# Masking every attention score tile on TensorE instead of a third of them

**Profiler page.** How to read it: one execution, slowest core, us unless ns; L and a number is a source line. 1 busy time by engine, 2 the same in 40 slices (tenths; PEclk the granted TensorE clock), 3 DMA queues, 4 the chain that set the end, 5 groups by cost and what they waited for, 6 DMA issues and landing times.

```text
span 288.4 us, 3831 instructions; the slowest of 8 cores (283.9 to 288.4 us)
## 1 busy us (share of the span) xinstructions
PE 243.1 (84%) x1183; PEld 143.3 (50%) x1183; DVE 243.1 (84%) x444; ACT 129.1 (45%) x228; POOL 169.6 (59%) x118
## 2 busy tenths in 40 slices
PE   7379399989899869856999999989968499968995
PEld 7258277763455345414465655644534156512564
DVE  2561859378998998999999999999999978998843
ACT  1444341245455715561475376334643033548630
POOL 5454560037836991597639964995388636993300
PEclk9999779999999997998799999997999779968999
DMA  7969997005401740260008000844071000100003
GB/s 153 282 89 326 231 231 183 5 0 123 99 2 38 184 148 2 63 155 2 3 9 207 7 0 23 195 143 154 0 174 46 36 3 36 41 36 0 2 0 145
DMA packets 16676, 25.81 MB, mean 89 GB/s; under 512 B 3984, under 2 KB 4240, under 8 KB 16656
## 3 DMA queue, kind: packets, MB, share of 16 engines
q1 hardware_dynamic: 16592, 25.56, 34.9%
q10 hardware_dynamic: 64, 0.02, 0.0%
HBM read 10.75 MB, written 2.10 MB: 45 GB/s over the span
## 4 chain that ended last, share of the span: by engine, by line
PE 46%; DVE 30%; issue 10%; SPq 6%; DMA 3%; ACT 2%; DVEq 0%; ACTq 0%
PE work L943 15%; DVE probs L830 11%; DVE max L781 9%; PE value L1045 8%; PE max L997 7%; PE score L1021 6%; DMA res<-in_adj_dram 3%; SPq L414 3%; PE work L1054 2%; DVE top L781 2%; PE score L1020 2%; DVE mask_q L771 2%; SPq L378 2%; PE max L1039 1%; ACT probs L657 1%
## 5 line engine op out<-in xcount | busy, mean ns | idle before, releaser
L657 ACT ACTIVATE probs<-score 128x512 f32<-128x512 f32 x128 | 73.1, 598 | 66.6 <-PE score L1021 61.1
L781 DVE CUSTOM_DVE_ANT_0 max<-max,mask_q 128x512 f32<-128x512 f32 x128 | 86.1, 707 | 15.0 <-PE max L997 11.8
L830 DVE SCALAR_TENSOR_TENSOR probs<-mask_k,probs 128x512 f32<-128x512 bf16 x85 | 87.2, 1059 | 2.2 <-ACT probs L657 2.2
L530 POOL TENSOR_TENSOR prob_sum<-prob_sum,probs 128x512 f32<-128x512 f32 x49 | 75.4, 1565 | 5.7 <-DVE probs L830 3.1
L523 POOL TENSOR_TENSOR prob_sum<-probs 128x512 f32<-128x512 f32 x28 | 38.0, 1367 | 62.2 <-ACT probs L657 24.0
L997 PE MATMUL max<-stacks 96*128 96x512 f32 x128 | 54.5, 442 | 12.3 <-DVE top L781 12.0
L1021 PE MATMUL score<-stacks 98*128 98x512 f32 x128 | 60.8, 498 | 2.0 <-ACT probs L657 1.8
L1045 PE MATMUL value<-probs,v_sb 128*32 128x512 f32 x256 | 38.5, 676 | 7.4 <-DVE probs L830 7.4
L997 PEld LDWEIGHTS max<-stacks 96*128 96x128 f32 x128 | 25.0, 198 | 35.0 <-DVE top L781 30.8
L1021 PEld LDWEIGHTS score<-stacks 98*128 98x128 f32 x128 | 25.5, 202 | 14.0 <-ACT probs L657 6.4
L1020 PE MATMUL score<-mask_k,identb 128*128 128x512 bf16 x43 | 17.2, 401 | 1.9 <-DMA stacks<-top_lo 1.1
(11 more groups left out here) (143 smaller groups left out, 399.3 us busy)
## 6 DMA issues: line engine op xcount, KB each, us to landing
stacks<-parts SPq DMA_DIRECT2D x84, 128.0 KB, 2.3
x_sb<-in_x_dram SPq DMA_DIRECT2D x12, 256.0 KB, 5.0
stacks<-attn_hi SPq DMA_DIRECT2D x12, 128.0 KB, 3.6
probs<-in_L_gnn_Wq_dram SPq DMA_DIRECT2D x2, 512.0 KB, 8.3
probs<-in_L_gnn_Wk_dram SPq DMA_DIRECT2D x1, 1024.0 KB, 11.8
prob_sum<-in_L_gnn_Wv_dram SPq DMA_DIRECT2D x1, 1024.0 KB, 12.4
res<-in_adj_dram SPq DMA_DIRECT2D x4, 256.0 KB, 9.9
probs<-in_L_gnn_Wo_dram SPq DMA_DIRECT2D x1, 1024.0 KB, 13.4
```

The costliest lines, as they stand in the source:

```text
L530: pool.tensor_tensor(prob_sum[:, j, :], prob_sum[:, j, :], probs[:, s % 2, j, :], ALU.add).then_inc(add_done, 1)
L657: act.activation(probs[:, s % 2, j, :], score_bank[j % 2][:, :], ACT.Exp, scale=SCALE).then_inc(exp_done, 1)
L781: dve.tensor_tensor_reduce(scores[:, :], scores[:, :], mask_q[:, t, :], 1.0, NEG_MAX, ALU.add, ALU.max, top[:, j * T + t:j * T + t + 1]).t ...
L830: dve.scalar_tensor_tensor(probs[:, s % 2, j, :], mask_k[:, s, :], -MASKED_EXP * MASKED, probs[:, s % 2, j, :], ALU.add, ALU.min).then_inc ...
```

**Starting point.**

| | before |
|---|---|
| median time, range of 3 runs | 289.11 us, 288.51 to 289.7 |
| profiled execution, span of the slowest core | 288.4 us |
| TensorE (PE) busy | 243.1 us, 84%, 1183 matmuls |
| VectorE (DVE) busy | 243.1 us, 84% |
| GpSimd (POOL) busy | 169.6 us, 59% |
| ScalarE (ACT) busy | 129.1 us, 45% |
| chain that ended last, by engine | PE 46%, DVE 30%, issue 10%, SPq 6% |
| mean granted TensorE clock of the slowest core | 0.941 |

**Task.**

```python
# x (16, 512, 512) f32, adj (16, 512, 512) int32 of 0 and 1 with ones on the diagonal
# 16 heads of 32; weights 512 x 512, biases 512
h = maximum(layernorm(x), 0)
q, k, v = heads(h @ Wq + bq), heads(h @ Wk + bk), heads(h @ Wv + bv)
scores = einsum('bhqd,bhkd->bhqk', q, k) / sqrt(32)
scores = where(adj[:, None] == 0, -inf, scores)
attn = softmax(scores, axis=-1)
out = einsum('bhqk,bhkd->bhqd', attn, v)
return x + merge_heads(out) @ Wo + bo
```

**Patch.** The table `MASKED_LATER` becomes empty for every group, slot and head. So `score` issues the identity matmul ahead of all 128 score matmuls of a core instead of 43, VectorE's `mask_later` is never called (it was, 85 times), and the waits for `later_masked` fall away, in TensorE's `values`, in GpSimd's `add_tiles`, in VectorE's `add_last_tiles` and in ScalarE's copy of `mask_k`.

```diff
-SOME_LATER, MANY_LATER, MOST_LATER = ([(2, 3), (3,), (3,), (2, 3)], [(1, 2, 3), (3,), (2, 3), (1, 2, 3)],
-                                      [(1, 2, 3)] * 4)
-LAST_LATER = [(0, 1, 2, 3), (0, 1, 2), (0, 1, 2), (0, 1, 2)]
-
-MASKED_LATER = [SOME_LATER, MANY_LATER] + [MOST_LATER] * 4 + [MANY_LATER, LAST_LATER]
-
-
+MASKED_LATER = [[()] * 4] * 8
```

**Forecast.** VectorE, without slack from about 105 us but elastic, was taken as the bound, TensorE as a nearly as tight second. Sum: 289 + 20 (matmuls) - 20 (idle time) - 5 (clock) = 284 us, range 276 to 294.

**After the run.** The edit saved 4.5% of the run time.

The changed kernel took 275.44 us (median of 4 runs, 273.89 to 277.37) where the kernel before, beside it, took 288.81 us: a ratio of 0.9546, interval 0.9499 to 0.9593, so 13.4 us or 4.5% faster. The profiled executions, 272.7 us after and 288.4 us before, differ by 15.7 us. In some executions a part of the cores was granted a lower clock and the program took up to 17 us longer; every time and ratio given here is of the others. The forecast was 284 us with a range down to 276.

A forecast was written before the change was run, and what follows sets the result against it.

The forecast's parts named there:

- VectorE's load was elastic: VectorE, without slack from about 105 us: masking operations average 1059 ns, so its full rows overstate what it must do.
- the removed waits: TensorE's waits for VectorE, 12.0 us ahead of maxima products and 7.4 us ahead of values, plus small gaps: about 20 us go.
- the regained clock: Where TensorE's waits were long its clock was low; a denser TensorE should hold the full clock, estimated at 5 us.
- I count them whole, as TensorE works in order: 85 added identity matmuls in TensorE's stream, 0.23 us each at the full clock, charged in full: 20 us.
- Dense groups: In the dense head groups added matmuls and removed waits cancel; the gain comes from the loose groups.
- Last group: The last head group may lose up to 3 us.
- The strongest way to the other side: TensorE already bounds the dense and last groups, only half the idle time goes: about 294 us; chance of slower 0.27.

**Why the prediction was right on the direction and wrong on the size.**

The forecast was faster, 284 us, range 276 to 294. The kernel took 275.4 us beside 288.8 before: faster, by 13.4 us instead of 5, and 0.6 us outside the range.

**The main cause.** The 85 masking operations kept VectorE's queue full, and GpSimd's additions stretched them (1059 ns on average over a median of 686). The row maxima that free TensorE's banks stood behind them in the queue and came late: TensorE waited 12.0 us for them before and 3.9 us after, and ran at a lower clock around such waits. Leaving those operations out, with the same matmuls on TensorE, is worth 19.0 us (294.4 to 275.4). Putting 85 operations of the same form back into the changed kernel, for which nobody waits, brought it to 303.7 us; 85 operations with one input, which GpSimd doesn't stretch (691 ns on average instead of 1117), only to 281.3 us. The matmuls that replace them cost 5.4 to 6.9 us.

**Right: that VectorE's load was elastic, and that removing it frees TensorE.** The prediction said that an operation of 1059 ns on average overstates what VectorE has to do, and put the removed waits at 20 us and the regained clock at 5 us. The removal measured 20.5 us with no matmuls added (289.0 to 268.5) and 19.0 us with them. The two terms together, 25 us, were 4.5 to 6 us too large. With neither the operations nor the added matmuls, TensorE had the same 1183 matmuls as before, was idle for 29.3 us instead of 45.3 and busy for 236.5 us instead of 243.1: 16.0 us of idle time against the 20 forecast, and 6.6 us of busy time against the 5 for the clock. What the forecast didn't name is the cause of the elasticity, GpSimd's additions.

**Wrong: "I count them whole, as TensorE works in order".** This is the step that failed. 85 matmuls at a distance of 0.23 us make 20 us, and that distance is right: it stands in dense stretches of the traces of both kernels. But the sum charged it everywhere. Measured, the 85 cost 6.9 us on top of a kernel without either way of masking, and 5.4 us on top of the kernel before. In that second case the profiles show where the rest went. TensorE's idle time fell by 9.4 us (45.3 to 35.9), as an engine that works in order still has gaps and a matmul that is ready falls into one. Its busy time rose by 13.0 us and not by 20, while the mean clock rose from 0.941 to 0.957. Issuing the 85 again in the changed kernel cost 12.3 us, as idle time fell only from 23.4 to 20.0 us.

With 6 us in place of 20, and 20 in place of 25, the sum is 289 + 6 - 20 = 275 us. So the forecast was nearer than its terms by luck: the matmuls were 13 to 15 us too dear, and the removal, 4.5 to 6 us too large, made up for a part of that.

**Clock and idle time.** The prediction gave the clock a term of its own. In the third head group TensorE was busy for 24.66 us at a granted clock of 0.89, and afterwards for 22.83 us at 1.00 with more matmuls. Of the two levels, 1.2 and 2.4 GHz, a mean of 0.89 means that 22% of that stretch, 6.8 us of 31.1, ran at the lower one. Over the whole span the same working gives 34 us before (a mean of 0.941 over 288.4 us) and 21 us after (0.961 over 272.7 us). Not all of it was gained where the groups are: ahead of 102.6 us the clock even fell, from 0.97 to 0.93. Work done at half speed takes twice the time, so at most 6.5 us of busy time came back. That is an estimate from the rows. It is a part of why 85 more matmuls raised TensorE's busy time by only 6.2 us, and the rest stays open; 18 of the matmuls are missing from the record.

By the Trainium skill, "TensorE: Matmul & The Clock Gate", section "HAM oscillation — how this bites in real kernels", waiting gaps between bursts of matmuls throttle the array again. Most rows of the kernel before agree: the groups with 5.5 to 6.4 us of idle time in some 30 had 0.89 to 0.94, and the densest, with 0.4 us in 25.3, had 1.00. The share of idle time alone doesn't decide it, though: the first part of the last group had 0.83 with 2.4 us in 20.0, and the tail 1.00 with 3.3 us in 14.9.

**Dense groups, right in kind and too mild.** The prediction had added matmuls and removed waits cancel there. The two dense groups grew from 58.8 to 63.9 us. Part of that was a new wait: one Newton correction on VectorE (`newton`, for the reciprocal of the softmax denominator; a median of 0.75 us) took 6.79 us while GpSimd worked without a pause, and TensorE then waited 3.9 us for a maximum. It stands on all 8 cores of the changed kernel (6.77 to 6.79 us); in the kernel before the longest took 1.73 us. In the run with the masking operations cut to 16 columns it took at most 1.78 us, and that kernel was 2.5 us faster than the changed one, by two runs; no run took this wait out alone.

**Last group, wrong.** "May lose up to 3 us": from its first exponential to the end it went from 34.9 to 32.2 us. VectorE's share of its first part fell from 17.57 to 5.51 us, and the clock rose from 0.83 to 1.00.

**The strongest way to the other side did not occur.** It supposed that only half of the 20 us of idle time that the forecast removes goes and the matmuls are paid in full, 294 us. Idle time fell by 16.0 us without the added matmuls and by 21.9 us with them, and the matmuls cost 5.4 to 6.9 us, not 20.

**What was not the cause.** The waits for masked tiles, 7.4 us of TensorE's ahead of the values and 19.0 us of GpSimd's in the trace before, looked like part of the gain. With every such wait kept and the operations cut to 16 columns the kernel took 272.6 and 273.2 us, no slower than the changed one, though GpSimd still waited 17.4 us. And operations that nobody waits for brought the loss back. So the waits cost nothing by themselves that these runs show; what they cost together with long operations was not taken apart.

**What to carry to other kernels.**

Price an addition to an engine by the idle time that it can fall into and not by its distance in a dense stretch alone; the two bounds are nothing and the full distance, and a run with both the old and the new work in place gives the number. Before moving work between two engines, compare the mean and the median of its operations. Here a mean of 1059 ns over a median of 686 was the sign that another engine stretched them, and taking them away gave back more than their own length: 85 of 686 ns are 58 us, while VectorE's busy time fell by 72.1 us and GpSimd's by 17.6. Afterwards look for the longest operation of each kind, as the new order can hold a wait of its own. An engine at 84% busy on average with a queue in front of another engine's banks can be the bottleneck even where nobody waits for its results.

**What the runs showed of the hardware.**

- VectorE's 128x512 operation with two SBUF inputs took 0.69 us alone and up to 1.78 us beside GpSimd's additions; one such operation, started as GpSimd was in the middle of 7 operations in a row, took 6.79 us and ended 0.5 us after GpSimd had run out of work. The timeline of the changed kernel, VectorE and GpSimd:

```profile
117.55 7.47 POOL L524 TENSOR_TENSOR prob_sum<-prob_sum,probs 128x512 f32<-128x512 f32 x6
...
120.03 6.79 DVE L808 SCALAR_TENSOR_TENSOR newton<-newton,attn 128x512 f32<-128x512 f32 x1
124.95 1.33 POOL L500 TENSOR_TENSOR attn_lo<-attn,attn_hi 128x512 fp32r<-128x512 f32 x1
...
126.90 1.38 POOL L494 TENSOR_TENSOR attn<-newton,recip 128x512 f32<-128x512 f32 x1 [0.63 <-DVE newton L808]
```

- GpSimd is stretched too: the addition has a median of 1710 ns before and 1286 ns after, with shortest ones of 1261 and 1259 ns. A VectorE operation with one input (`bn_stats`) stayed between 680 and 697 ns and left the additions at a median of 1282 ns.
- The Trainium skill, "SBUF — State Buffer", section "Who interferes with whom", has a VectorE instruction with two SBUF inputs contend with a GpSimd instruction that reads SBUF, and one with a single input not (outside certain modes). The 85 operations of either kind agree with it, 1117 against 691 ns on average.
- Operations of the two-input form that GpSimd had to wait for had a median of 686 ns (mean 1059), those that it didn't 986 ns (mean 1117). That a dependence keeps the two engines apart is one reading; no run tests it.
- Cut from 512 to 16 columns, the masking operation had a median of 171 ns and a shortest of 157, but a mean of 442 and a longest of 1331 ns, about the length of one of GpSimd's additions. A short operation was held up too.
